# Eight-core latent attention with a gate: the blocks of work of every engine in another order

**Profile.** One profiled execution on the slowest core, in us unless ns is written; L12 is line 12 of the kernel. 1 busy time (PEld: TensorE's weight loads), 2 busy tenths in 40 slices (PEclk: granted clock), 3 DMA queues, 4 the chain that ended last, 5 costly groups with the idle time before them and its releaser, 6 DMA issues.

```text
span 148.1 us, 3670 instructions; the slowest of 8 cores (146.1 to 148.1 us)
## 1 busy us (share of the span) xinstructions
PE 136.5 (92%) x1326; PEld 113.0 (76%) x1326; DVE 115.9 (78%) x285; ACT 96.6 (65%) x246; POOL 82.4 (56%) x85
## 2 busy tenths in 40 slices
PE   5949878999699999999999999999999999999990
PEld 2539757898488888889898988897987876777880
DVE  0436399999888998999998869688678699579661
ACT  4053757669999999988987595558755565547100
POOL 4000494484636601999900286737895879489910
PEclk9999999999999999999999999999999999999997
DMA  4999999999999970000029223508282509530002
GB/s 136 231 298 324 326 287 276 337 311 309 319 339 334 321 152 7 2 4 0 2 75 387 115 66 69 219 0 315 114 283 53 237 2 339 153 150 0 0 0 75
DMA packets 6386, 25.80 MB, mean 174 GB/s; under 512 B 736, under 2 KB 1248, under 8 KB 4832
## 3 DMA queue, kind: packets, MB, share of 16 engines
q1 hardware_dynamic: 6368, 25.56, 53.3%
HBM read 25.30 MB, written 0.26 MB: 173 GB/s over the span
## 4 chain that ended last, share of the span: by engine, by line
PE 74%; ACT 8%; DVE 6%; DMA 5%; issue 3%; SPq 1%
PE ps_t L565 9%; DMA wv<-x 5%; PE ps_y L452 5%; PE ps_gap L504 5%; PE ps_y L454 4%; PE ps_y L453 4%; PE ps_long L452 4%; PE ps_long L601 4%; PE ps_long L454 4%; PE ps_long L453 4%; PE ps_pv L585 3%; PE ps_pv L589 2%; PE ps_pv L586 2%; PE ps_gap L512 2%; PE ps_pv L519 2%
## 5 line engine op out<-in xcount | busy, mean ns | idle before, releaser
L1134 POOL TENSOR_TENSOR wo_lo<-wo_raw,wo_hi 128x512 fp32r<-128x512 f32 x11 | 15.1, 1384 | 12.1 <-DVE wo_hi L934 12.1
L908 DVE TENSOR_TENSOR pt_lo_long<-ps_t,pt_hi_long 128x512 f16<-128x512 f32 (+3 forms) x32 | 17.3, 584 | 5.3 <-ACT pt_hi_long L762 5.2
L893 DVE CUSTOM_DVE_ANT_0 sm_long<-ps_long,causal 128x1024 f32<-128x1024 f32 (+3 forms) x16 | 16.3, 1016 | 1.2 <-PE ps_long L454 0.6
L1114 POOL TENSOR_TENSOR b_lo<-pack,b_hi 128x256 fp32r<-128x256 f32 x8 | 6.2, 771 | 19.8 <-ACT b_hi L725 19.4
L751 ACT ACTIVATE p_long<-sm_long,row_min 128x1024 f32<-128x1024 f32 (+3 forms) x16 | 15.9, 996 | 1.5 <-DVE row_min L893 1.5
L762 ACT CAST pt_hi_long<-ps_t 128x512 f16<-128x512 f32 (+3 forms) x32 | 14.5, 507 | 2.7 <-PE ps_t L565 2.7
L770 ACT ACTIVATE o_row<-ps_pv,row_rcp 128x64 f32<-128x64 f32 x32 | 10.2, 319 | 8.5 <-PE ps_pv L589 7.2
L565 PE MATMUL ps_t<-ident,p_long 128*128 128x128 f32 x104 | 14.4, 275 | 0.1
L452 PE MATMUL ps_long<-k_hi,q_hi 128*128 128x512 f32 (+2 forms) x32 | 12.5, 392 | 0.0
L565 PEld LDWEIGHTS ps_t<-ident,p_long 128*128 128x128 f32 x104 | 11.7, 141 | 0.7 <-DVE pt_lo_short L908 0.3
L454 PE MATMUL ps_long<-k_hi,q_lo 128*128 128x512 f32 (+2 forms) x32 | 11.3, 353 | 0.0
(11 more groups left out here) (276 smaller groups left out, 452.4 us busy)
## 6 DMA issues: line engine op xcount, KB each, us to landing
wo_raw<-wo_t SPq DMA_DIRECT2D x8, 1024.0 KB, 5.9
pack<-q_pack SPq DMA_DIRECT2D x8, 768.0 KB, 10.3
wv<-x SPq DMA_DIRECT2D x4, 256.0 KB, 6.6
wo_raw<-x SPq DMA_DIRECT2D x4, 256.0 KB, 6.9
x_t<-x_cols SPq DMA_DIRECT2D x4, 256.0 KB, 8.1
wo_raw<-w_scale SPq DMA_DIRECT2D x1, 1024.0 KB, 8.2
wo_raw<-w_zero SPq DMA_DIRECT2D x1, 1024.0 KB, 11.2
x_t<-w_int SPq DMA_DIRECT2D x1, 1024.0 KB, 10.7
```

What stands on the lines that cost most here:

```text
L893: dve.tensor_tensor_reduce(masked[:, 0:width], ps[:, start:start + width], causal[:, S - width:S], -SCALE, -MASKED, ALU.add, ALU.min, row_ ...
L908: dve.tensor_tensor(lo[:, cols], ps_t[k % 2][:, 0:width], hi[:, cols], ALU.subtract).then_inc(pt_done, 1)
L1134: pool.tensor_tensor(w_lo, w, f32(w_hi), ALU.subtract).then_inc(wo_done, 1)
```

**Old kernel.**

- time, median of 3: 149.02 us (148.93 to 149.15)
- the profiled execution: 149.88 us, span of its slowest core 148.1 us
- spans of the 8 cores: 146.1 to 148.1 us
- PE busy: 136.5 us (92%)
- DVE busy: 115.9 us (78%)
- ACT busy: 96.6 us (65%)
- POOL busy: 82.4 us (56%)
- moved by DMA: 25.80 MB, mean 174 GB/s
- chain that ended last: PE 74%, ACT 8%, DVE 6%, DMA 5%, issue 3%, SPq 1%

**Task.**

```python
xn = layernorm(x)                                   # x: 1024 x 512
q = rms_norm(xn @ wq_a.T, q_norm_w) @ wq_b.T        # 32 heads, 128 + 64 columns each; latent of 192
kv = xn @ wkv_a.T                                   # latent of 64 and 64 rope columns, shared by the heads
kv_up = rms_norm(kv[..., :64], kv_norm_w) @ wkv_b.T
scores = (q_nope . k_nope + rope(q_pe) . rope(k_pe)) / sqrt(192), causal
s = (softmax(scores) @ v) @ wo.T
W = (W_q - zeros) * scales * scale2 * mask          # 512 x 512, groups of 16
g = silu(xn @ W.T + bias)
out = x + s * g
```

**Change tried.** The lists of calls are rewritten; the blocks themselves, their waits, their buffers and their sizes stay. On SyncE the key weights go first and the own rows move from fourth to sixth place. On TensorE the fourth row transposition goes ahead of the first key product, and the own products ahead of the fourth key product. On ScalarE `query_norm_squares` goes ahead of `key_squares(0)`; on VectorE `key_sums(0)` stays ahead of `query_latents`, and `key_variances(0)` and `key_norms(0)` go behind it. In the attention units many blocks trade places by a few positions on PE, ACT and DVE, and on GpSimd two blocks move by one or two.

```diff
@@ -438,12 +438,12 @@
         def stored():
             sp.wait_ge(out_done, 32)
 
-        load_x(0); load_key_weights(); load_x(1); load_own(); load_x(2); load_x(3); load_query_weights(); load_own_tables()
-        load_pack(0); load_pack(1); load_key_rope(0); load_pack(2); load_x(4); load_x_t(4); load_pack(3); load_x(5)
-        load_x_t(5); load_x_t(6); load_own_mask(); load_x(6); load_x(7); load_pack(4); load_x_t(7); load_key_rope(1)
-        load_pack(5); load_pack(6); load_gate_tables(); load_gate_zeros(); load_gate_weights(); load_gate_mask(); load_pack(7)
-        load_wv(0); load_wv(1); load_wo(0); load_wo(1); load_wv(2); load_wo(2); load_wo(3); load_gate_rows(); load_wo(4)
-        load_wo(5); load_wo(6); load_wv(3); load_wo(7); store(0); store(1); stored()
+        load_key_weights(); load_x(0); load_x(1); load_x(2); load_x(3); load_own(); load_query_weights(); load_pack(0)
+        load_key_rope(0); load_own_tables(); load_pack(1); load_pack(2); load_x_t(4); load_x_t(5); load_x_t(6); load_pack(3)
+        load_x(4); load_x(5); load_own_mask(); load_x(6); load_x(7); load_x_t(7); load_pack(4); load_key_rope(1)
+        load_pack(5); load_pack(6); load_gate_tables(); load_gate_zeros(); load_wv(0); load_gate_weights(); load_gate_mask()
+        load_pack(7); load_wo(0); load_wo(1); load_wv(1); load_wo(2); load_gate_rows(); load_wo(3); load_wo(4); load_wv(2)
+        load_wv(3); load_wo(5); load_wo(6); load_wo(7); store(0); store(1); stored()
 
     @block.tensor
     def _(pe):
@@ -658,39 +658,39 @@
-        warm_up(2, 4); row_transposes(0); key_weight_transposes(); row_transposes(1); row_transposes(2); key_product(0)
-        key_product(1); row_transposes(3); key_product(2); own_transposes(); key_product(3); own_products(); query_weights(0)
-        query_latent_transposes(); query_weights(1); queries(0); query_weights(2); queries(1); key_transposes(0)
-        query_transposes(0); queries(2); key_product(4); query_transposes(1); query_weights(3); key_product(5); scores(0)
-        query_transposes(2); key_product(6); scores(1); queries(3); scores(2); prob_transposes(0); query_weights(4)
-        key_product(7); prob_transposes(1); query_transposes(3); scores(3); weighted_latents(0); prob_transposes(2); scores(4)
-        queries(4); scores(5); weighted_latents(1); prob_transposes(3); query_weights(5); key_transposes(1); scores(6)
-        attended_transposes(0); prob_transposes(4); query_transposes(4); weighted_latents(2); scores(7); scores(8)
...
-        output_product(15); value_products(5); attended_transposes(13); scores(31); prob_transposes(29); weighted_latents(28)
-        gate_product(); prob_transposes(30); weighted_latents(29); output_product(16); prob_transposes(31)
-        attended_transposes(14); output_product(17); weighted_latents(30); output_product(18); weighted_latents(31)
-        output_product(19); attended_transposes(15); output_product(20); output_product(21); value_products(6)
-        output_product(22); value_products(7); output_product(23); output_product(24); output_product(25); output_product(26)
-        output_product(27); last_products(0); last_products(1)
+        warm_up(2, 4); row_transposes(0); key_weight_transposes(); row_transposes(1); row_transposes(2); row_transposes(3)
+        key_product(0); key_product(1); key_product(2); own_transposes(); own_products(); key_product(3); query_weights(0)
+        query_latent_transposes(); query_weights(1); queries(0); query_weights(2); key_transposes(0); queries(1); queries(2)
+        query_transposes(0); key_product(4); query_transposes(1); key_product(5); query_weights(3); scores(0)
+        query_transposes(2); key_product(6); scores(1); queries(3); scores(2); prob_transposes(0); key_product(7)
+        prob_transposes(1); query_weights(4); query_transposes(3); scores(3); weighted_latents(0); prob_transposes(2)
+        weighted_latents(1); scores(4); queries(4); scores(5); query_weights(5); prob_transposes(3); key_transposes(1)
+        attended_transposes(0); scores(6); weighted_latents(2); prob_transposes(4); query_transposes(4); weighted_latents(3)
...
+        prob_transposes(28); value_products(5); weighted_latents(27); prob_transposes(29); attended_transposes(13)
+        gate_product(); weighted_latents(28); prob_transposes(30); output_product(16); output_product(17)
+        weighted_latents(29); prob_transposes(31); attended_transposes(14); output_product(18); weighted_latents(30)
+        output_product(19); weighted_latents(31); output_product(20); attended_transposes(15); output_product(21)
+        value_products(6); value_products(7); output_product(22); output_product(23); output_product(24); output_product(25)
+        output_product(26); output_product(27); last_products(0); last_products(1)
@@ -827,35 +827,36 @@
-        root_loaded(); rows_taken(0); key_weights_taken(); rows_taken(1); own_deviations(); rows_taken(2); rows_taken(3)
-        own_taken(); key_squares(0); round_rope_weights(0); query_norm_squares(); key_scales(0); key_rope_columns(0)
-        query_weights_taken(0); query_latents_taken(); round_rope_weights(1); query_weights_taken(1); queries_taken(0)
-        round_rope_weights(2); query_weights_taken(2); queries_taken(1); query_columns_taken(0); keys_taken(0)
-        queries_taken(2); query_columns_taken(1); round_rope_weights(3); query_weights_taken(3); query_columns_taken(2)
-        softmax_exp(0); queries_taken(3); round_rope_weights(4); softmax_exp(1); softmax_exp(2); prob_parts(0)
-        query_weights_taken(4); key_squares(1); key_rope_columns(1); query_columns_taken(3); prob_parts(1); attended_rows(0)
-        key_scales(1); softmax_exp(3); queries_taken(4); attended_rows(1); prob_parts(2); round_rope_weights(5); prob_parts(3)
-        softmax_exp(4); keys_taken(1); attended_columns(0); query_weights_taken(5); softmax_exp(5); prob_parts(4)
-        attended_rows(2); round_rope_weights(6); softmax_exp(6); query_columns_taken(4); prob_parts(5); attended_rows(3)
...
-        attended_rows(28); softmax_exp(31); prob_parts(30); attended_rows(29); attended_columns(14); prob_parts(31)
-        attended_rows(30); attended_rows(31); attended_columns(15); gate_taken(); values_taken(6); values_taken(7)
+        rows_taken(0); rows_taken(1); key_weights_taken(); root_loaded(); rows_taken(2); own_deviations(); own_taken()
+        round_rope_weights(0); rows_taken(3); query_norm_squares(); key_squares(0); key_rope_columns(0)
+        query_weights_taken(0); round_rope_weights(1); query_latents_taken(); query_weights_taken(1); key_scales(0)
+        round_rope_weights(2); query_weights_taken(2); queries_taken(0); keys_taken(0); queries_taken(1); queries_taken(2)
+        query_columns_taken(0); query_columns_taken(1); round_rope_weights(3); query_weights_taken(3)
+        query_columns_taken(2); softmax_exp(0); softmax_exp(1); queries_taken(3); prob_parts(0); softmax_exp(2)
+        prob_parts(1); key_squares(1); round_rope_weights(4); query_weights_taken(4); query_columns_taken(3)
+        key_rope_columns(1); attended_rows(0); key_scales(1); softmax_exp(3); queries_taken(4); attended_rows(1)
+        prob_parts(2); softmax_exp(4); attended_columns(0); prob_parts(3); keys_taken(1); attended_rows(2)
+        round_rope_weights(5); query_weights_taken(5); query_columns_taken(4); softmax_exp(5); round_rope_weights(6)
...
+        prob_parts(28); values_taken(5); attended_rows(27); prob_parts(29); softmax_exp(30); attended_columns(13)
+        softmax_exp(31); prob_parts(30); attended_rows(28); attended_rows(29); prob_parts(31); attended_columns(14)
+        attended_rows(30); attended_rows(31); attended_columns(15); values_taken(6); values_taken(7); gate_taken()
@@ -1060,41 +1061,41 @@
-        key_weight_statistics(); key_statistics(0); key_weights_centred(); own_statistics(); key_statistics(1)
-        key_statistics(2); own_rows_normalised(); key_statistics(3); key_variances(0); key_sums(0); key_norms(0)
-        query_latents(); query_weight_rests(0); key_reciprocals(0); query_latent_rests(); key_latents(0); key_weights(0)
-        query_weight_rests(1); key_rope_scaled(0); query_rows(0); query_weight_rests(2); query_rows(1); key_statistics(4)
-        key_rests(0); query_column_rests(0); query_column_rests(1); key_statistics(5); query_weight_rests(3); masked_scores(0)
-        key_statistics(6); key_statistics(7); masked_scores(1); key_variances(1); query_column_rests(2); masked_scores(2)
-        query_rows(3); prob_rests(0); row_reciprocal(0); key_sums(1); key_norms(1); masked_scores(3); query_column_rests(3)
-        query_weight_rests(4); prob_rests(1); key_reciprocals(1); masked_scores(4); row_reciprocal(1); key_latents(1)
...
-        round_output_weights(22); prob_rests(28); value_rests(5); round_output_weights(23); row_reciprocal(30); prob_rests(29)
-        masked_scores(31); row_reciprocal(31); round_output_weights(24); prob_rests(30); gate_scaled()
```

(107 more changed lines are left out.)

37 lines of the change are left out of this document (removed).

**Estimate beforehand.** The prediction took PE, busy for 136.5 of 148.0 us, to set the time. From 149.0 us it summed head 0, middle -0.5 and the later stretch 0 to 148.5 us, range 147.2 to 149.7.

**Effect.** Change in run time: +4.6%.

The changed kernel took 156.17 us (155.98 to 156.33, 4 runs) against 149.09 us of the kernel before, a ratio of 1.0465 with a 95% interval of 1.0427 to 1.0502. It is slower by 7.1 us, outside the forecast range.

The account below looks back on a forecast made before the run.

Parts of the forecast that it names:

- between 70 and 140 us PE is busy throughout: Late stretch of the kernel: windows show PE busy, so the reordering there should give about nothing, 0 us.
- the sum: The whole forecast: 149.0 us before, head 0, middle -0.5, the stretch from 70 to 140 us 0, giving 148.5 us.
- the strongest other side: Before 45 us: variances and norms delay first queries by 0.4 us, packs come later; 149.5 us; chance of slower 0.31.
- the wait for the second group's queries goes: Window of 30 to 40 us: weighted latents fill about 0.5 us of PE's 1.4 us idle; net -0.5 us.
- the head: Kernel start: x wait falls about 0.8 us, mostly given back; latents ready at about 19.1 us; net 0 (-0.3 to +0.5).
- the slow side: The way to 149.5 us: VectorE's variances and norms between query latents and rests hold back first queries by 0.4 us.

**Why the prediction was wrong.**

The prediction said 148.5 us with a range of 147.2 to 149.7; measured were 156.17 us, 1.0465 times the kernel before.

**The main cause.** The new order puts three or four of VectorE's roundings of output weights ahead of a probability rest that is ready and that PE waits for. Within such a group two or three of the roundings run into GpSimd's rest of an earlier head and take 0.9 to 1.5 us instead of 0.42. The first such rest ran 4.9 us after its input was there, and PE idled 1.3, 1.8 and 0.3 us in the three windows from 90 to 120 us, where it had been without a gap. Shown by two edits. With three probability rests moved up past the roundings, and nothing else, the changed kernel took 153.29 us (ratio 1.020). PE's idle time in that stretch fell from 3.4 to 1.9 us and the drop of the clock behind it was gone; most of what stayed was a wait for masked scores behind the same roundings. With GpSimd's rests cut to 8 of 512 columns, so that the two engines hardly meet, it took 150.3 us (ratio 1.001), while the same cut on the old order gave 149.41 us (0.995): the 4.65% between the orders shrank to 0.6%.

**The clock.** A core that kept the full clock was 4.7 us longer than before; the slowest core, with a granted clock of 0.83 in the windows of 20 to 30 and 100 to 110 us, 3.7 us longer than that one. Six of the eight cores had the second drop, and it came behind the two idle gaps that start at 93 us. The Trainium skill, page "TensorE: Matmul & The Clock Gate", section "What's actually happening", has the two levels as 1.2 and 2.4 GHz and says that recent activity of PE decides between them; the trace agrees in that each drop stands behind waits. Not every core falls on the same waits, so the link was read and not isolated. The prediction had no term for the clock.

The first drop, near 20 us, is in both orders, and only the new one pays for it. In the kernel before, one core fell to 0.50 of the clock at 20 to 22 us and still ended at 147.1 us, among the others' 146.1 to 148.1. With GpSimd's rests cut, cores with one drop took 147.0 us in the old order and 148.3 us in the new one, cores without one 147.1 and 146.9 us (medians). With only the first third in the new order it was 148.7 against 146.7 us. Why the old order absorbs the drop stays open.

**The step that failed: between 70 and 140 us PE is busy throughout, so the reordering there should give about nothing.** It took a busy PE for one that cannot be delayed. That PE has no gap tells only that no gain is to be had there. Whether a loss is to be had depends on how near the other engines come, and the same windows showed VectorE 72 to 93% busy, working in turns on PE's banks. With the new order of everything from about 50 us on alone, the kernel took 155.5 us (ratio 1.0405): six of the seven lost microseconds sit in the part that the sum set to zero. The range failed with it, since the strongest other side, 149.5 us, looked only at the first 45 us.

**Held: the wait for the second group's queries goes.** The forecast was that PE fills about 0.5 us of the 1.4 us before those scores. The wait is gone, and PE's idle time from 30 to 40 us fell from 1.4 to 0.1 us on the slowest core and from 1.45 to 0.66 us on core 4. But the gain of 0.5 us forecast from it did not reach the end of the kernel, since the head lost as much.

**Failed too: the head nets 0, with the query latents ready as before, at about 19.1 us.** That time was read from the slowest core, which had waited 2.1 us for x; the other cores had waited 0 to 1.2 us. On core 4 the latents were ready at 16.95 us in the kernel before and at 17.96 us in the changed one. The own products did wait 0.7 us for the copied rows (0.6 forecast). What makes the latents late is the sum of the key squares, which stands ahead of them on VectorE. It had run long before them and now comes just before them, behind the fourth key product. Core 4 of the kernel before:

```profile
14.38 0.42 DVE L987 TENSOR_REDUCE k_sq<-p_long 128x4 f32<-128x256 f32 x1 [3.02 <-ACT p_long L808]
...
16.75 0.20 DVE L1011 COPY qn<-qn 128x64 f32<-128x64 f32 x1
```

Core 4 of the changed kernel:

```profile
16.78 0.42 DVE L988 TENSOR_REDUCE k_sq<-p_long 128x4 f32<-128x256 f32 x1 [4.66 <-ACT p_long L808]
```

Behind the latents, the variances and norms took 0.8 us where 0.4 us was set for them on the slow side, but only about 0.3 us of it shows, since the rests behind them had waited for other inputs before. The first `queries` block started at 20.3 us in the median of the cores, before at 19.1 us. The changed kernel's chain on core 4 shows these steps, the end of the latents first:

```profile
17.76 0.20 DVE qn L1012
17.96 0.30 DVE k_mv L983 x4
...
18.28 0.32 DVE k_scale L997
...
18.62 0.16 DVE k_scale L1000
```

With the new order of the first third alone the kernel took 150.69 us (ratio 1.0073, interval 1.0035 to 1.0112). On its cores at the full clock the later queries and the shorter wait before the second group cancel: they took 146.7 us (median), as in the kernel before, where the sum had a gain of 0.5 us. The 1.1 us go with the lower clock, as told above.

**What stays open.** With GpSimd's rests cut, the two orders are 0.6% apart. Cores at the full clock are equal (146.9 us in the new order, 147.1 us in the old one), so this remainder goes with the early drop of the clock, which no edit took away. The old order has one group of three roundings ahead of a probability rest as well, and PE had no gap there, so a group alone does not decide; how much other work PE has at hand does too, and this was not varied by itself. Moving the three rests up left 1.9 us of idle PE, 1.3 us of it the wait for masked scores; whether moving those too brings the changed kernel to its 150.3 us was not tried.

**What to carry to other kernels.**

A stretch in which the bounding engine never idles has nothing to win and much to lose: ask of a new order which ready input of that engine now stands behind other work, and how long that work can last at worst. Take the worst duration of an operation, not its median, where it can run into another engine's. And an order is one thing across engines: putting one engine's list back alone made this kernel slower (163 us) than either complete order, as PE's list had moved with it and now stood 3.6 us at another place.

Read the start of a kernel from a core in the middle of the eight. The slowest one had a wait of 2.1 us for a transfer that the others had not, and it hid that the new order makes the first queries late.

**What the runs showed of the hardware.**

A VectorE cast of 128x512 from fp32 to the rounded form, SBUF to SBUF, takes 0.40 to 0.43 us where it meets no GpSimd work and up to 1.54 us when it starts inside a GpSimd `tensor_tensor` of two SBUF inputs (1.3 us alone). With GpSimd's operations cut to 8 columns nearly all 32 casts took 0.42 us. The Trainium skill, page "SBUF — State Buffer", section "Who interferes with whom", says that VectorE in its two-port mode, which casts can enter, and GpSimd exclude each other for the whole instruction, and that the one that starts second waits; the traces agree: the cast that starts at 90.43 us on core 4 of the changed kernel takes 1.52 us and ends 0.3 us behind the GpSimd operation under way, which ends at 91.67 us.

VectorE's total hardly moved (115.9 us before, 115.6 us after, on the slowest cores), as the casts met GpSimd in both orders: all 32 together took 21.9 us before and 24.2 us after on core 4. What the change made worse is less how often they meet than what stands behind them when they do.

A drop of the granted clock has no fixed price. With GpSimd's rests cut, the one near 20 us cost 1.4 us in the new order (148.3 against 146.9 us) and nothing measurable in the old one (147.0 against 147.1 us).
